# Masked keys as copies of the null key, the last group routed in two parts, and filler products on TensorE, in a decoder layer with routed experts

### What does this kernel compute?

```python
x = layernorm(x + causal_self_attention(x, Wq, Wk, Wv))          # one head of 128
# cross attention: 16 heads of 64; one null key and value beside the 120 of the context
k = concat([null_kv[0], context @ Wk]); v = concat([null_kv[1], context @ Wv])
sim = where(concat([True, mask]), q @ k.T * scale, -max)
x = layernorm(x + layernorm(softmax(sim) @ v @ Wout) * g_out)
# mixture of 8 experts, 2 for each token, 2560 places for each expert in order of tokens
top_v, top_i = top_k(x @ Wg.T, 2); gates = softmax(top_v)
place = cumsum(onehot(top_i)) - 1                                 # place >= 2560: dropped
x = layernorm(x + sum(gates * expert(x)))
```

### What does the change do?

The context gets a 97th row that is 1 for a masked key and 0 for others, and a masked key's 96 features are set to 0; the weights of the keys get the null key as their 97th row. So a masked key's projection is the null key itself, and column 120 is the null key proper. The masked copies' probabilities are taken out of each sum again: the number of masked keys times the null key's probability. VectorE makes this context (`mask_ctx`) in step 2 of the group before. The mask products and their selecting matrix, made by GpSimd, are gone. After the pipeline the last group is routed in a part of three sequences and a part of one, with products of constants (`spin`) between TensorE's parts, and 50 of them at the end; two copies of the rows go from GpSimd to ScalarE; and in the last step the second half's scores come before the turning of probabilities. At the start the context's mask, and a null key for each head, are loaded early.

```diff
 # sync, at the start; load_ctx(g) likewise loads the mask with the context
+sp.dma_start(mask_u8[:].rearrange("p b j -> p (b j)"),
+             mask[0:GB].rearrange("(o b) j -> o (b j)", o=1).broadcast_to([128, GB * S2])).then_inc(s["ctx_in"], 16)
+sp.dma_start(wk_f[C:C + 1].rearrange("o (h e) -> o h e", h=H),
+             null_kv[0:1, :].unsqueeze(1).broadcast_to([1, H, E])).then_inc(s["wk_in"], 16)
 # gpsimd: split_ctx reads ctx_valid, select is gone
-            pool.wait_ge(s["scores_done"], 2 * GB * (g + 1))
-            select(g + 1)
             self_scale(g + 1)
 # gpsimd, after the groups
+rsqrt(rs2[:, early_three], mv2[:, early_three, 1], lne2[:, early_three]).then_inc(s["x2_rstd"], 1)
...
 scatter(0)
 pool.wait_ge(s["out_var"], B)
 rsqrt(rs_o[:], mv_o[:, 1:2], lne_o[:]).then_inc(s["out_rstd"], 1)
-pool.wait_ge(s["r2_var"], NG)
-rsqrt(rs2[:], mv2[:, :, 1], lne2[:]).then_inc(s["x2_rstd"], 1)
-for b in range(1, GB):
-    scatter(b)
+scatter(1)
+pool.wait_ge(s["r2_var"], NG + 1)
+rsqrt(rs2[:, last_one], mv2[:, last_one, 1], lne2[:, last_one]).then_inc(s["x2_rstd"], 1)
+scatter(2)
+scatter(3)
 pool.wait_ge(s["slots_done"], NG)
 pool.wait_ge(s["rows_laid"], NG)
-for b in range(GB):
+for b in range(GB - 1):
     scatter(b, routed_last)
+pool.wait_ge(s["slots_done"], NG + 1)
+pool.wait_ge(s["rows_laid"], NG + 1)
+scatter(GB - 1, routed_last)
 # vector
+def mask_ctx(g):
+    dve.wait_ge(s["ctx_in"], g * 32 + 32)
+    wait(dve, s["ctxT_split"], g)
+    v.scalar_tensor_tensor(ctx_valid[:, :, 0:S2], mask_u8[:C + 1], less[:, 0:1], ctxT[:],
+                           ALU.add, ALU.mult).then_inc(s["ctx_masked"], 1)
+    v.tensor_reduce(valid[:], mask_u8[:], AX_X, ALU.add).then_inc(s["valid_set"], 1)
+mask_ctx(0)                                   # before wqk is scaled
 def sum_probs(m, par, half, b):
     chain.link(v.tensor_reduce(total[half][:], part, AX_X, ALU.add))
+    chain.link(v.scalar_tensor_tensor(total[half][:], part[:, :, S2], hidden[:, b:b + 1], total[half][:],
+                                      ALU.mult, ALU.add))
     v.reciprocal(rec[half][:], total[half][:]).then_inc(s["totals_done"], 1)
 # vector, group(g)
+        if k == 0 and c:
+            count_hidden(g)                   # hidden = valid - 120, 128x4
...
         if k == 2 and more(g):
             self_residual(g + 1)
+            mask_ctx(g + 1)
 # vector, after the groups
-out_apply(NG)
-route_top2(NG)
-route_ranks(NG)
-route_slots(NG)
+out_apply(NG, early_three)
+out_stats(NG, 1)
+route_top2(NG, early_three, (0,))
+out_residual(NG, 1)
+route_top2(NG, early_three, (1,))
+out_apply(NG + 1, last_one)
+route_ranks(NG, early_three)
+route_slots(NG, early_three)
+route_top2(NG + 1, last_one)
...
+route_slots(NG + 1, last_one)
 # tensor
-def mask_scores(k):
-    for b in range(2):
-        mm(ps_s[:, b, 0:HB * KEYS].rearrange("p (i j) -> p i j", i=HB), sel[E * b:E * (b + 1), k, :],
-           mask_b[E * b:E * (b + 1), :].unsqueeze(1).broadcast_to([E, HB, KEYS]), start=True, stop=False)
 # tensor, after the groups
+def spin(n):
+    for _ in range(n):
+        mm(ps_v[:, 1, :].rearrange("p (a n) -> p a n", a=4), ones_b[:],
+           before[:].unsqueeze(1).broadcast_to([128, 4, 128]), start=True, stop=True)
+turn_part(NG, early_three, ps_s[:, 0, :])
+spin(2)
+logits_part(NG, early_three, ps_s[:, 1, :])
+spin(8)
...                                           # ranks of the three
+spin(5)
+turn_part(NG + 1, last_one, ps_t[:, 0, :])
+spin(2)
+logits_part(NG + 1, last_one, ps_t[:, 1, :])
+spin(14)
...                                           # ranks of the one
+spin(50)
```

More of the change, by code:

```diff
@@ L125, in decoder @@
         unused = sb("unused", [128, FILL_ROWS // 128, DW])
[L126 to L129, removed]
+        less = sb("less", [C + 1, 1])
         wqk = sb("wqk", [D, D])
@@ L132, in decoder @@
         wq_hi, wq_lo = sb("wq_hi", [D, H * E], F32R), sb("wq_lo", [D, H * E], F32R)
-        wk_hi, wk_lo = sb("wk_hi", [C, H * E], F32R), sb("wk_lo", [C, H * E], F32R)
+        wk_hi, wk_lo = sb("wk_hi", [C + 1, H * E], F32R), sb("wk_lo", [C + 1, H * E], F32R)
         wv_hi, wv_lo = sb("wv_hi", [C, H * E], F32R), sb("wv_lo", [C, H * E], F32R)
@@ L138, in decoder @@
         wgT = sb("wgT", [D, X])
-        mask_u8 = sb("mask_u8", [128, S2], U8)
-        mask_f = sb("mask_f", [128, S2])
+        mask_u8 = sb("mask_u8", [128, GB, S2], U8)
+        valid, hidden = sb("valid", [128, GB]), sb("hidden", [128, GB])
         w1_all = sb("w1_all", [D, X, 2 * FI])
@@ L158, in decoder @@
         x1T_hi, x1T_lo = sb("x1T_hi", [D, GB, T], F32R), sb("x1T_lo", [D, GB, T], F32R)
-        ctxT = sb("ctxT", [C, GB, S2])
-        ctxT_hi, ctxT_lo = sb("ctxT_hi", [C, GB, S2], F32R), sb("ctxT_lo", [C, GB, S2], F32R)
+        ctxT = sb("ctxT", [C + 1, GB, S2])
+        ctx_valid = sb("ctx_valid", [C + 1, GB, KEYS])
+        ctxT_hi, ctxT_lo = sb("ctxT_hi", [C + 1, GB, KEYS], F32R), sb("ctxT_lo", [C + 1, GB, KEYS], F32R)
         qT = sb("qT", [128, HP, GB, T])
@@ L196, in decoder @@
         s = {}
-        for name in """self_in small_in causal_set wq_in wk_in wv_in wout_in ffn_in mask_in ident_set unused_set rows_set token_no zero_set consts setup_qk setup_done
-                       mask_set mask_lower null_set wq_scaled wq_his wq_split wk_his wk_split wv_split ctx_hi_set sel_set
+        for name in """self_in small_in causal_set wq_in wk_in wv_in wout_in ffn_in ident_set unused_set rows_set token_no zero_set consts setup_qk setup_done
+                       wq_scaled wq_his wq_split wk_his wk_split wv_split ctx_masked ctx_hi_set valid_set consts_ctx
                        x_in xT_in ctx_in xs_filled ys_filled x2_saved scattered
@@ L215, in decoder @@
             wqT_a, wkT_a = eb("wqT_a", [D, D]), eb("wkT_a", [D, D])
-            wq_f, wk_f, wv_f = eb("wq_f", [D, H * E]), eb("wk_f", [C, H * E]), eb("wv_f", [C, H * E])
+            wq_f, wk_f, wv_f = eb("wq_f", [D, H * E]), eb("wk_f", [C + 1, H * E]), eb("wv_f", [C, H * E])
         xgT_hi, xgT_lo = sb("xgT_hi", [D, SG], F32R), sb("xgT_lo", [D, SG], F32R)
@@ L277, in first_bank @@
             return pair[:, slot % 2, :]
+        every, early_three, last_one = slice(0, GB), slice(0, GB - 1), slice(GB - 1, GB)
         def all_groups(eng, group, chain=None, links=0):
@@ L314, in _ @@
             sp.dma_start(x_raw[:], x[0:GB].rearrange("b t d -> t b d")).then_inc(s["x_in"], 16)
-            for half in range(2):
-                sp.dma_start(mask_u8[B * half:B * (half + 1), :], mask).then_inc(s["mask_in"], 16)
-                sp.dma_start(null_k[E * half:E * (half + 1), :], null_kv[0].rearrange("(e o) -> e o", o=1)).then_inc(s["mask_in"], 16)
             sp.dma_start(wv_f[:], wkv[:, H * E:2 * H * E]).then_inc(s["wv_in"], 16)
@@ L353, in load_ctx @@
                 sp.wait_ge(s["ctxT_split"], g)
-                sp.dma_start(ctxT[:].rearrange("p b j -> p (b j)"), flat_of(ctxT_in, g)).then_inc(s["ctx_in"], 16)
+                sp.wait_ge(s["valid_set"], g)
+                sp.dma_start(ctxT[:C].rearrange("p b j -> p (b j)"), flat_of(ctxT_in, g)).then_inc(s["ctx_in"], 16)
+                part = mask[g * GB:(g + 1) * GB] if isinstance(g, int) else mask[bass.ds(g * GB, GB)]
+                sp.dma_start(mask_u8[:].rearrange("p b j -> p (b j)"),
+                             part.rearrange("(o b) j -> o (b j)", o=1).broadcast_to([128, GB * S2])).then_inc(s["ctx_in"], 16)
             load_ctx(1)
@@ L366, in group @@
                 if routes(g):
-                    sp.wait_ge(s["x2_done"], g)
+                    sp.wait_ge(s["x2_done"], NG + 1 if isinstance(g, int) and g == NG else g)
                     of = slice((g - 1) * GB, g * GB) if isinstance(g, int) else bass.ds((g - 1) * GB, GB)
@@ L453, in split_ctx @@
             def split_ctx(g):
-                pool.wait_ge(s["ctx_in"], g * 16 + 16)
+                pool.wait_ge(s["ctx_masked"], g + 1)
                 alone(pool)
-                pool.tensor_copy(ctxT_hi[:], ctxT[:]).then_inc(s["ctx_hi_set"], 1)
+                pool.tensor_copy(ctxT_hi[:], ctx_valid[:]).then_inc(s["ctx_hi_set"], 1)
                 pool.wait_ge(s["ctx_hi_set"], g + 1)
                 alone(pool)
[L460 to L466, removed]
+                pool.tensor_tensor(ctxT_lo[:], ctx_valid[:], ctxT_hi[:].bitcast(F32), ALU.subtract).then_inc(s["ctxT_split"], 1)
             chain.link(pool.memset(causal[:], 0.0))
@@ L471, in _ @@
             chain.link(pool.memset(neg_half[:], -0.5))
[L472 to L476, removed]
+            chain.link(pool.memset(less[:C], 0.0))
+            chain.link(pool.memset(less[C:C + 1], -1.0))
+            chain.link(pool.memset(ctxT[C:C + 1], -1.0))
+            chain.link(pool.memset(ctx_valid[:C, :, S2:KEYS], 0.0))
+            pool.memset(ctx_valid[C:C + 1, :, S2:KEYS], 1.0).then_inc(s["consts_ctx"], 1)
+            pool.wait_ge(s["consts_ctx"], 1)
             chain.link(pool.memset(zeros[:], 0.0))
@@ L574, in group @@
```

(202 more changed lines are left out.)

23 lines of the change are left out of this document (2 added, 21 removed).

### What does the profiler show before the change?

The page is one execution under the profiler, slowest core; times in us unless marked ns, Lnnn a source line. Parts: engine busy times, 40 slices in busy tenths (PEclk is TensorE's granted clock), DMA queues, the critical chain, the costliest instruction groups (busy, mean ns, idle before and its releaser), DMA issues.

```text
span 1265.1 us, 28403 instructions
## 1 busy us (share of the span) xinstructions
PE 1143.2 (90%) x9795; PEld 973.7 (77%) x9795; DVE 948.8 (75%) x2176; ACT 712.7 (56%) x1127; POOL 735.5 (58%) x817
## 2 busy tenths in 40 slices
PE   6999999999999999999999999999983599999910
PEld 4788888888888888888888888888873488887810
DVE  3668787878778787878787787878775277777747
ACT  4666756666666666666766666666652133333317
POOL 4344475646565565746474655556464367777756
PEclk8999999999999999999999999999996699999965
DMA  7660210101010010101010100000000223332348
GB/s 225 237 181 26 73 42 13 41 15 35 17 31 25 23 37 10 38 14 39 17 35 17 31 25 23 29 18 21 8 24 28 66 78 101 90 95 82 94 133 284
DMA packets 62187, 76.61 MB, mean 61 GB/s; under 512 B 8539, under 2 KB 44388, under 8 KB 62145
## 3 DMA queue, kind: packets, MB, share of 16 engines
q1 hardware_dynamic: 52928, 59.06, 15.0%
q0 software_dynamic: 9216, 17.01, 4.1%
HBM read 35.73 MB, written 42.39 MB: 62 GB/s over the span
## 4 chain that ended last, share of the span: by engine, by line
PE 63%; DVE 13%; issue 11%; POOL 7%; ACT 2%; DMA 2%; POOLq 0%; DVEq 0%; SPq 0%; ACTq 0%
PE ps_work L1277 8%; PE ps_turned L1161 8%; PE ps_values L1263 7%; PE ps_scores L1249 6%; POOL result_rows L616 6%; PE ps_values L1165 3%; PE ps_work L1165 3%; PE ps_values L1166 2%; PE ps_values L1167 2%; PE ps_turned L1165 2%; PE ps_work L1166 2%; PE ps_work L1167 2%; PE ps_scores L1244 2%; PE ps_turned L1166 2%; PE ps_turned L1167 2%
## 5 line engine op out<-in xcount | busy, mean ns | idle before, releaser
L526 POOL TENSOR_TENSOR P<-P,rec 128x968 f32<-128x968 f32 x128 | 231.2, 1806 | 171.1 <-DVE rec L930 169.8
L918 DVE TENSOR_REDUCE top<-ps_scores 128x8 f32<-128x968 f32 x128 | 147.8, 1155 | 76.0 <-PE ps_scores L1249 72.5
L616 POOL DMA_INDIRECT result_rows<-kT,qT x160 | 158.1, 988 | 73.5 <-issue 48.9
L692 ACT ACTIVATE P<-shifted,rn 128x968 f32<-128x968 f32 x128 | 140.8, 1100 | 88.1 <-DVE shifted L921 87.9
L532 POOL DMA_INDIRECT routed_rows<-routed,slot x120 | 124.3, 1036 | 89.6 <-DVE slot L973 56.2
L928 DVE TENSOR_REDUCE total<-P 128x8 f32<-128x968 f32 x128 | 147.9, 1156 | 31.2 <-ACT P L692 27.8
L921 DVE TENSOR_TENSOR shifted<-ps_scores,top 128x968 f32<-128x968 f32 x128 | 149.3, 1166 | 5.5
L1263 PE MATMUL ps_values<-PT,V 121*64 121x128 f32 x2048 | 144.3, 281 | 3.8 <-ACT PT L644 3.5
L1161 PE MATMUL ps_turned<-ident,P 128*121 128x128 f32 x1024 | 143.8, 283 | 2.0 <-POOL P L526 1.8
L644 ACT ACTIVATE PT<-ps_turned 121x1024 f32<-121x1024 f32 x128 | 130.3, 1018 | 19.2 <-PE ps_turned L1161 15.8
L1161 PEld LDWEIGHTS ps_turned<-ident,P 128*121 128x121 f32 x1024 | 121.6, 183 | 23.1 <-issue 18.5
(11 more groups left out here) (213 smaller groups left out, 2393.2 us busy)
## 6 DMA issues: line engine op xcount, KB each, us to landing
routed_rows<-unused SPq DMA_DIRECT2D x20, 524.0 KB, 6.8
qT<-routed_rows SPq DMA_DIRECT2D x40, 262.0 KB, 2.7
qT<-result_rows SPq DMA_DIRECT2D x16, 512.0 KB, 4.6
xT<-in_xT_dram SPq DMA_DIRECT2D x16, 256.0 KB, 2.6
x_raw<-in_x_dram SPq DMA_DIRECT2D x16, 256.0 KB, 2.7
result_rows<-zeros SPq DMA_DIRECT2D x8, 512.0 KB, 6.5
result_rows<-x SPq DMA_DIRECT2D x16, 256.0 KB, 2.3
out_dram<-P SPq DMA_DIRECT2D x16, 256.0 KB, 3.3
```

The lines of the kernel that those rows point to most:

```text
L526: pool.tensor_tensor(part, part, rec[half][:].unsqueeze(2).broadcast_to([T, HH, KEYS]), ALU.mult).then_inc(s["probs_normed"], 1)
L616: pool.indirect_dma_start(out=ys_d, out_offset=bass.IndirectOffsetOnAxis(ap=xg[u % RING][:, r, D:D + 1].bitcast(I32), axis=0), in_=yg[u % ...
L692: nc.scalar.activation(P[k % 2][:, HH * half:HH * (half + 1), :].rearrange("p h j -> p (h j)"), shifted[half][:].rearrange("p b h j -> p ( ...
L918: chain.link(v.tensor_reduce(top[:], scores, AX_X, ALU.max))
```

### How fast was the old version?

| what | value |
|---|---|
| median of 3 runs | 1268.31 us |
| the profiled execution's own time | 1266.95 us |
| its span in the profile | 1265.1 us |
| TensorE products / VectorE / ScalarE / GpSimd busy | 1143.2 / 948.8 / 712.7 / 735.5 us |
| share of the chain that ended last: TensorE / VectorE / GpSimd | 63% / 13% / 7% |
| mask products (L1244) on that chain | 2% |
| one steady group, from 322.30 to 380.40 us: TensorE / VectorE busy | 57.73 / 47.51 of 58.10 us |
| from 960 to 1003 us: TensorE busy, mean granted clock | 11.92 of 43.00 us, 0.56 |

### What was expected?

VectorE's run of work up to x1 was taken to bound each group, with TensorE waiting. Before 1268 + 19 (thirteen groups) - 8 (tail) + 1 (start-up) = 1280 us, leaned to 1278 us, range 1252 to 1288.

### Did it help?

The kernel now needs 3.8% more time.

The changed kernel takes 1318.43 us (median of 4 runs, 1311.42 to 1320.01) beside 1268.6 us of before: ratio 1.0384, 95% interval 1.0346 to 1.0422. It is slower, as forecast, but by 50 us and outside the range given.

A forecast was written before the change was run, and what follows sets the result against it.

The forecast's parts named there:

- VectorE's added work on the way to x1: Six sum corrections and the masking before the next group's x1: 2.45 us more on VectorE, so TensorE waits for x1.
- 1.5 us a group: Forecast growth of a steady group after slacks, other waiting and one mask pair are taken off VectorE's 2.45 us.
- slacks: VectorE's 0.36 us wait before one maximum and 0.25 us between x1's end and TensorE turning it, both taken off.
- where 19 had been set: Thirteen loop groups, each about 1.5 us longer, were forecast to add 19 us.
- The second period, set at about nothing: Start of the group loop: the first two groups and the last were forecast to about cancel.
- The rival of 27 us: TensorE's removed mask products count in full, VectorE's additions fit its gaps: 1234 us, about 1250 at half; faster 0.30.
- The end of the routing: After the groups: six of eight scatters move ahead of the last sequence's routing, 5 to 6 us less; 8 with kept clock.
- The 3 us from a kept clock: At the first expert products: keeping TensorE busy should save about 3 us of slow products.
- The start: Start-up: VectorE masks before scaling wqk, adding 1 us.

### Why was the prediction right in its direction and far too low?

**The main cause, as forecast: VectorE's added work on the way to x1.** The prediction held that masking the context and correcting eight sums a group would make x1 late and TensorE wait for it. It does: TensorE stood 1.50 us for x1 where it had not waited before, and a steady group took 60.7 us at full clock for 58.1. With the masking at a place where VectorE waits anyway the kernel took 1276.55 us; with the corrections left out, 1276.75 us; with both, 1257.91 us, beside 1267.82 us of before. So VectorE's additions on that stretch are the whole loss, the fall of the clock behind the wait included.

**Mis-sized: 1.5 us a group, measured 2.55.** The prediction counted 1.25 us for the masking, from a reduction of like size, and 0.20 us for each of six corrections, 2.45 us in all. The masking took 1.01 + 0.64 us, its first operation behind a GpSimd copy that had just begun; a correction cost 0.27 us with its start (1.63 us for six). Taken out together the two are worth 3.0 us a period (60.7 to 57.7), where 2.45 had been set. And nearly a microsecond was taken off for slacks and the removed mask products, where 0.44 us was seen (58.14 to 57.70): of the 0.25 us between x1 and its turning, called a slack, 0.14 us was hand-over, as TensorE still started so long after x1 when it had waited for it (382.94 to 383.08). Thirteen periods lost 33 us, where 19 had been set.

**Missing: TensorE's clock.** No term stood for it. Behind the new wait the granted clock fell to 0.50 for some 8 to 10 us in two of thirteen groups, and for less in three more: 13.5 us. The second period, set at about nothing, lost 5.5 us with a fall of some 10 us in it. Six products of constants in front of that wait kept the clock at full in the thirteen groups and brought the kernel from 1318.43 to 1302.76 us. A wait on TensorE was priced at its length only, and it cost more.

**The rival of 27 us was not there to be had.** The strongest way to the faster side priced a pair of mask products at the 0.22 us between its start and that of the first score. But those products hid the load of the scores' first weights. Without them a half takes 1.12 us, with them 1.20: some 0.08 us a half, or 0.66 us of busy time a group by the windows, about 10 us over the kernel. With the masking early and the corrections left out, 0.44 us a group were seen.

**The end of the routing: 8 us set, 1 seen.** Moving six scatters forward, priced at 5 to 6 us, gave that: from the first of the last sixteen scatters to the last it took 24.1 us, 29.7 before. But the first of them came 4.4 us later behind the last causal mask (101.6 for 97.2 us), as that stretch holds one more late x1, with another fall of the clock (0.52 for 3 us), and a last group with the longer sums on VectorE; so 1.1 us were left. With the masking early and the corrections left out, the first of the sixteen came after 96.5 us, and the last 6.3 us sooner after that mask than before (120.6 for 126.9 us). The 3 us from a kept clock did not come, and no run shows them: 50 products of constants ended at 1042.3 us, TensorE then waited 2.89 us for the rows, its granted clock was 0.54 over the next 3.8 us, and the first expert products took 0.63 us, as before.

**The start: 1 us set, 2.7 measured.** VectorE stood 2.05 us for the mask's load and then masked and counted for 1.2 us before it could scale the self-attention weights.

### What carries over to other kernels?

Before work is moved from the busiest engine to the second, follow the second engine's own run of work between two points where it truly waits; if these waits are tenths of a microsecond, each added operation lengthens the loop by itself plus its start. The same work can cost little at the point where that engine waits longest: here the masking at the start of a group, not behind the residual. Price a product by the time from its start to that of the next work with and without it, not by the gap to its neighbour, and give any new wait on TensorE a second price, the clock behind it.

### What did the runs show of the hardware?

- The same wait for x1 in the changed kernel left the clock at 1.00 in eight of thirteen groups and took it to 0.50 in five, for 2 to 10 us. Which groups were hit is not explained by any run here. The times of this kernel spread more (1311.42 to 1320.01 us, beside 1257.28 to 1258.43 with the masking early and no corrections), and its fastest run is the one with the highest mean granted clock (0.963, beside 0.956 and 0.957).
- VectorE's masking product, with two inputs in SBUF, took 0.72 us at the start of the kernel with GpSimd idle, 1.01 us when a GpSimd copy of 0.52 us ran as it started, and 2.22 us when a GpSimd product of 1.80 us had begun 0.09 us earlier: in the last two cases it ended 0.5 us after GpSimd's operation. The Trainium skill ("SBUF — State Buffer", section "SBUF: two separate sides") says that a VectorE operation with two SBUF inputs and a GpSimd operation that reads SBUF share a port pair as an exclusive lock; the three durations agree with it.
- Sixteen score products took 1.05 us behind the mask products and 1.16 us without them: the first two took 0.26 us each when their weight loads began with the mask products 0.22 us earlier, and 0.37 us when these loads began with them.
